# Attention with a feed-forward branch on eight cores: a separate event for the joined row maxima, later feed-forward mixes, and subtractions moved from VectorE to GpSimd

**Profile.** How to read it: one execution, slowest core, us unless ns; L and a number is a source line. 1 busy time by engine, 2 the same in 40 slices (tenths; PEclk the granted TensorE clock), 3 DMA queues, 4 the chain that set the end, 5 groups by cost and what they waited for, 6 DMA issues and landing times.

```text
span 372.9 us, 6067 instructions; the slowest of 8 cores (366.6 to 372.9 us)
## 1 busy us (share of the span) xinstructions
PE 343.8 (92%) x1723; PEld 234.1 (63%) x1723; DVE 247.0 (66%) x543; ACT 166.0 (45%) x331; POOL 266.4 (71%) x352
## 2 busy tenths in 40 slices
PE   6888799989989999999999999999997999979994
PEld 2556478745656676757675767576854756665652
DVE  3869973388459836984698469846966666834642
ACT  1440622544255426542655264526454653518441
POOL 7646627768867987787779767976798567672770
PEclk9999989989999999999999999999999999989999
DMA  6884387001950294029501950194039400000002
GB/s 145 253 219 125 92 180 190 2 0 31 228 139 0 66 215 92 0 51 218 127 4 29 229 110 0 21 223 99 0 104 224 99 0 2 1 0 2 0 28 85
DMA packets 18672, 33.89 MB, mean 91 GB/s; under 512 B 4048, under 2 KB 11216, under 8 KB 18640
## 3 DMA queue, kind: packets, MB, share of 16 engines
q1 hardware_dynamic: 17632, 32.28, 37.2%
q10 hardware_dynamic: 1008, 1.23, 1.3%
HBM read 7.22 MB, written 1.05 MB: 22 GB/s over the span
## 4 chain that ended last, share of the span: by engine, by line
PE 69%; DVE 8%; DMA 7%; SPq 5%; issue 4%; POOL 3%; ACT 2%; ACTq 1%; DVEq 0%
PE y_ps L652 15%; PE g_ps L618 9%; PE st_ps L638 8%; PE st_ps L639 7%; PE g_ps L587 7%; PE g_ps L684 6%; DMA k<-parts 5%; PE g_ps L599 4%; PE g_ps L659 4%; DMA out_acc<-x 2%; PE g_ps L694 2%; SPq L525 2%; DVE parts L967 2%; PE g_ps L702 2%; PE g_ps L710 2%
## 5 line engine op out<-in xcount | busy, mean ns | idle before, releaser
L1131 POOL TENSOR_TENSOR acc_sb<-acc_sb,p_sb 128x512 f32<-128x512 f32 (+3 forms) x154 | 153.0, 1025 | 28.9 <-PE y_ps L652 28.9
L853 ACT ACTIVATE p_sb<-st_ps 128x512 f32<-128x512 f32 (+3 forms) x160 | 73.7, 468 | 106.6 <-PE st_ps L639 93.5
L638 PE MATMUL st_ps<-q,k 128*128 128x512 f32 (+1 forms) x192 | 75.7, 395 | 1.3 <-ACT p_sb L853 1.0
L618 PE MATMUL g_ps<-k,q 128*128 128x384 f32 (+3 forms) x192 | 63.1, 374 | 7.3 <-DMA k<-parts 3.2
L1008 DVE CUSTOM_DVE_ANT_0 masked<-g_ps,mask_b 128x256 bf16<-128x256 f32 (+3 forms) x128 | 61.0, 499 | 9.7 <-PE g_ps L618 8.9
L639 PE MATMUL st_ps<-q,k 65*128 65x512 f32 (+1 forms) x192 | 67.5, 352 | 0.0
L1012 DVE TENSOR_REDUCE far_low<-g_ps 128x1 f32<-128x384 f32 (+1 forms) x64 | 41.7, 651 | 24.2 <-PE g_ps L618 24.2
L652 PE MATMUL y_ps<-p_sb,v 128*64 128x512 f32 (+3 forms) x320 | 56.6, 472 | 0.0
L618 PEld LDWEIGHTS g_ps<-k,q 128*128 128x128 f32 (+1 forms) x192 | 35.8, 192 | 30.1 <-issue 15.8
L1118 POOL TENSOR_SCALAR_AFFINE_SELECT p_sb<-p_sb 128x128 f32<-128x128 f32 x112 | 35.1, 329 | 21.4 <-ACT p_sb L853 20.9
L994 DVE TENSOR_TENSOR out_acc<-g_ps,out_acc 128x512 f32<-128x512 f32 x32 | 22.0, 686 | 37.2 <-PE g_ps L684 37.2
(11 more groups left out here) (112 smaller groups left out, 514.4 us busy)
## 6 DMA issues: line engine op xcount, KB each, us to landing
k<-parts SPq DMA_DIRECT2D x84, 128.0 KB, 3.9
q<-parts SPq DMA_DIRECT2D x28, 256.0 KB, 4.1
q<-parts SPq DMA_DIRECT2D x32, 128.0 KB, 3.7
w_raw<-wqk SPq DMA_DIRECT2D x7, 256.0 KB, 4.3
out_acc<-x SPq DMA_DIRECT2D x4, 256.0 KB, 5.8
wv_raw<-wv SPq DMA_DIRECT2D x4, 256.0 KB, 5.4
wo_sb<-wo SPq DMA_DIRECT2D x1, 1024.0 KB, 6.4
k<-parts SPq DMA_DIRECT2D x16, 64.0 KB, 2.5
```

What stands on the lines that cost most here:

```text
L618: done(e, mm(g[:, 0:width], q_sb[s][0:rows, 0, h, P * t:P * t + P], k1[s][0:rows, h, lo:lo + width], start=True, stop=True))
L638: mm(st, k1[s][:, h, P * j:P * j + P], q_sb[s][:, 0, h, q], start=True, stop=False)
L853: A(probs(e.n), st_ps[e.n % 2][:, c0:HALF], ACT.Exp, scale=SCALE).then_inc(S["exp_done"], 1)
L1131: tt(a, a, probs(e.n), ALU.add).then_inc(S["acc_done"], 1)
```

**Starting point.**

| what | value |
|---|---|
| time, median of 3 runs | 375.3 us (373.99 to 376.14) |
| the profiled execution | 374.62 us, span of its slowest core 372.9 us |
| spans of the eight cores | 366.6 to 372.9 us, mean granted clock 0.982 to 0.991 |
| TensorE busy | 343.8 us, 92% of the span |
| GpSimd busy | 266.4 us, 71% |
| VectorE busy | 247.0 us, 66% |
| ScalarE busy | 166.0 us, 45% |
| costliest lines on the chain that ended last | P.V 15%, coarse q.k for the maxima 9%, the two score matmuls 8% and 7% |

**Reference program.**

```python
xn = layernorm(x)                                  # x: 8 x 1024 x 256, float32
q, k, v = split_heads(xn @ W_in.T + b_in)          # 16 heads of 64
q, k = rope(q), rope(k)
att = softmax(causal(q @ k.T / 8))
attn = (att @ v) @ W_out.T + b_out
# feed-forward branch, x_prev is xn moved down one token
xr = mu_r * xn + (1 - mu_r) * x_prev
xk = mu_k * xn + (1 - mu_k) * x_prev
ffn = sigmoid(xr @ W_r) * (square(relu(xk @ W_k)) @ W_v)
out = x + attn + ffn
```

**Modification.** The joining of the far maxima becomes an event of its own ("join"), directly behind the last maxima; before, VectorE did it in the event that transposes them, one event group later. The output projection of the first quarter moves behind P.V in step 1. The feed-forward mixes (ffs, ffx) and what follows them move by half a step to a step, and the exponential and the logarithm of the gate become two events. Unit 1's subtractions ("lo") move from VectorE to GpSimd with a semaphore of their own, as does that of unit 2's weights; the second subtraction of values' weights and the lo events of unit 1's first half move into unit 0's steps. VectorE normalises all four tiles of the first half. The rows of ones are set by GpSimd behind the first weights' subtraction. Some events of unit 1 and unit 0 change their step.

```diff
--- before.py
+++ after.py
@@ -115,6 +115,10 @@
     return [("mt", dict(far=1, u=u))]
 
 
+def joined(u):
+    return [("join", dict(u=u))]
+
+
 def values(k, u):
     return [("vproj", dict(k=k, u=u))]
 
@@ -150,8 +154,7 @@
         at[2, "a"] += far_row(u)
         if nxt < NP:
             at[2, "a"] += [("operands", dict(u=nxt, part=1)), ("operands_rest", dict(u=nxt))]
-        at[1, "a"] += out_project(0, prev)
-        at[1, "b"] += visit(prev, 9, 10, 11) + visit(u, 0) + acc(prev, 9, 10, 11) + acc(u, 1)
+        at[1, "b"] += joined(u) + visit(prev, 9, 10, 11) + visit(u, 0) + acc(prev, 9, 10, 11) + acc(u, 1) + out_project(0, prev)
         at[3, "b"] += row_sums(1, prev)
         at[2, "b"] += out_project(1, prev)
         at[5, "a"] += out_project(2, prev)
@@ -166,7 +169,7 @@
     if after < NP:
         at[2, "a" if u else "c"] += project(0, 0, after)
         at[3, "a"] += project(0, 1, after) + turn(0, after)
-        at[(6, "c") if u else (7, "a")] += split(0, after)[:2]
+        at[6, "c"] += split(0, after)[:2]
         at[7, "b"] += project(1, 0, after)
         at[8, "a"] += project(1, 1, after) + turn(1, after)
         at[7, "b"] += split(0, after)[2:]
@@ -181,17 +184,19 @@
         at[8, "c"] += [("wvhi", dict(u=third))]
         at[9, "a"] += [("wvlo", dict(u=third))]
     if u == 0:
-        at[1, "c"] += split(1, 1)[:1]
+        at[0, "c"] += [("wvlo", dict(u=2))]
+        at[1, "c"] += split(0, 1)[1:] + split(1, 1)[:1]
         at[2, "c"] += split(1, 1)[1:]
         for s, first, count in ((0, 8, 5), (1, 13, 5), (2, 18, 6)):
             at[s, "a"] += maxima(0, first, count // 2)
             at[s, "b"] += maxima(0, first + count // 2, count - count // 2)
         for s in range(4):
             at[s + 2, "c"] += values(s, 2)
+        at[2, "c"] = joined(0) + at[2, "c"]
         at[3, "a"] = far_row(0) + at[3, "a"]
         at[2, "c"] += [("operands", dict(u=1, part=h)) for h in range(2)] + [("operands_rest", dict(u=1))]
     if nxt < NP:
-        counts = (0, 0, 0, 0, 4, 3, 2, 2, 2, 3, 2, 2)
+        counts = (0, 0, 0, 0, 4, 1, 3, 3, 2, 3, 2, 2) if u == 1 else (0, 0, 0, 0, 4, 3, 2, 2, 2, 3, 2, 2)
         done = 0
         for s, count in enumerate(counts):
             mine = maxima(nxt, done, count)
@@ -211,9 +216,9 @@
     if u == NP - 2:
         for f, s in ((1, 4), (2, 8), (3, 11)):
             at[s, "a"] += ffn(f, "xsum")
-    for f, first in enumerate((0, 6, 12, 17)):
-        for kind, part, behind, place in (("ffs", 1, 0, "b"), ("ffs", 0, 0, "c"), ("ffx", 1, 1, "a"), ("ffx", 0, 1, "c"), ("ffk", 0, 2, "b"),
-                                          ("ffr", 0, 3, "a"), ("ffe", 0, 4, "a"), ("ffd", 0, 4, "c"), ("ffg", 0, 5, "b"), ("ffv", 0, 6, "a")):
+    for f, first in enumerate((0, 6, 12, 16)):
+        for kind, part, behind, place in (("ffs", 1, 0, "c"), ("ffs", 0, 1, "c"), ("ffx", 1, 2, "c"), ("ffx", 0, 3, "a"), ("ffk", 0, 3, "b"),
+                                          ("ffr", 0, 4, "a"), ("ffe", 0, 5, "b"), ("ffl", 0, 6, "a"), ("ffd", 0, 6, "a"), ("ffg", 0, 6, "c"), ("ffv", 0, 7, "b")):
             s = first + behind - STEPS * (u - NP + 2)
             if 0 <= s < STEPS:
                 at[s, place] += [(kind, dict(f=f, part=part))]
@@ -231,7 +236,7 @@
     lo = lambda half, u: split(half, u)[1:]
     ev = [("xload", dict(q=q)) for q in range(4)] + [("first_loads", {})]
     ev += [("stats", dict(q=0)), ("stats", dict(q=1)), ("ln", dict(half=0))]
-    ev += [("stats", dict(q=2)), ("stats", dict(q=3)), ("whi", dict(u=0)), ("wlo", dict(u=0)), ("warm", dict(k=18))]
+    ev += [("stats", dict(q=2)), ("stats", dict(q=3)), ("whi", dict(u=0)), ("wlo", dict(u=0)), ("row_of_ones", {}), ("warm", dict(k=18))]
     ev += [("xt", dict(half=0, c=c)) for c in range(CK)]
     ev += [("ln", dict(half=1)), ("wvhi", dict(u=0)), ("wvlo", dict(u=0)), ("whi", dict(u=1)), ("wlo", dict(u=1)), ("warm", dict(k=4))]
     ev += project(0, 0, 0) + project(0, 1, 0) + turn(0, 0)
@@ -242,7 +247,7 @@
     ev += turn(0, 1)[:1] + hi(1, 0) + turn(0, 1)[1:] + [("far_rounded", {})]
     ev += [("warm", dict(k=4))] + maxima(0, 0, 8) + lo(1, 0) + project(1, 0, 1) + [("mt", dict(far=0, u=0))] + [("far_rest", {}), ("far_operands", {})]
     ev += project(1, 1, 1) + [("whi", dict(u=2))] + turn(1, 1) + [("wlo", dict(u=2))]
-    ev += values(2, 0) + values(3, 0) + split(0, 1) + [("wvhi", dict(u=2)), ("wvlo", dict(u=2)), ("warm", dict(k=5))]
+    ev += values(2, 0) + values(3, 0) + split(0, 1)[:1] + [("wvhi", dict(u=2)), ("warm", dict(k=5))]
     return ev
 
 
@@ -288,7 +293,7 @@
         s.update({"w_hi_ready" if kind == "whi" else "w_lo_ready": 1})
     s.update({
         "hi": dict(hi_ready=1, hi_first=int(f.get("u") == 0 and f.get("half") == 0)),
-        "lo": dict(lo_ready=f.get("c", 0)),
+        "lo": {"lo_alone" if f.get("u") == 1 else "lo_ready": f.get("c", 0)},
         "operands": {"operands_second" if f.get("part") else "operands_first": 16 * Q_DMAS},
         "operands_rest": dict(operands_lo=16 * LO_DMAS),
         "near_operands": dict(near_hi=16 * 8),
@@ -306,11 +311,13 @@
         "oproj": dict(o_added=1),
         "store": dict(stored=16),
         "max": dict(max_done=1),
-        "mt": dict(max_joined=f.get("far", 0), mrow_copied=1, row_near=32 * (1 - f.get("far", 0)), row_far=32 * f.get("far", 0)),
+        "join": dict(max_joined=1),
+        "mt": dict(mrow_copied=1, row_near=32 * (1 - f.get("far", 0)), row_far=32 * f.get("far", 0)),
         "stats": dict(ln_stats=f.get("q", 0) % 2),
-        "ln": dict(ln_aggr=1, ln_var=1, ln_log=1, ln_rstd=1, xn_ready=1, xn_last=1),
+        "ln": dict(ln_aggr=1, ln_var=1, ln_log=1, ln_rstd=1, xn_ready=1, xn_last=f.get("half", 0)),
         "xb": dict(xb_ready=1),
         "xsum": dict(xT_ready=1),
+        "row_of_ones": dict(row_of_ones=2),
         "xt": dict(x_hi_ready=1, x_lo_ready=1),
         "wload": dict(w_loaded=16),
         "wvload": dict(wv_loaded=16),
@@ -321,7 +328,8 @@
         "ffx": dict(ff_mixed=1),
         "ffk": dict(relu_ready=1, act_ready=1),
         "ffr": dict(sig_split=2),
-        "ffe": dict(sig_exp=1, sig_ln=1),
+        "ffe": dict(sig_exp=1),
+        "ffl": dict(sig_ln=1),
         "ffd": dict(sig_diff=1),
         "ffg": dict(sig_ready=1),
         "ffv": dict(ff_gated=1, ff_added=1),
@@ -468,7 +476,7 @@
         w0_loaded, w1_loaded, wv0_loaded, tables_near, tables_far, small_in, weights_in, consts, zeroed = (
             sem(n) for n in ("w0_loaded", "w1_loaded", "wv0_loaded", "tables_near", "tables_far", "small_in", "weights_in",
                              "consts", "zeroed"))
-        N_SMALL, N_WEIGHTS, N_CONSTS = 3, 2, 5
+        N_SMALL, N_WEIGHTS, N_CONSTS = 3, 2, 3
 
         block = ctx.enter_context(nc.Block())
 
@@ -566,7 +574,8 @@
                 g = job(e)
                 pe.wait_ge(consts, N_CONSTS)
                 pe.wait_ge(S["xn_ready"], e.half + 1)
-                pe.wait_ge(S["xn_last"], e.half + 1)
+                if e.half:
+                    pe.wait_ge(S["xn_last"], 1)
                 for k in range(4):
                     ins = nc.tensor.transpose(g[:, P * k:P * k + P], xn[:, 4 * e.half + k, P * e.c:P * e.c + P], ident[:, :])
                 done(e, ins)
@@ -630,6 +639,7 @@
                 s = e.u % 2
                 if j == 0 and h == 0:
                     wait_operands(pe, e.u, half)
+                    pe.wait_ge(S["row_of_ones"], 2)
                     pe.wait_ge(S["row_far" if half else "row_near"], 32 * (e.u + 1))
                 if e.before("qk_done") >= 2:
                     pe.wait_ge(S["exp_done"], e.before("qk_done") - 1)
@@ -841,7 +851,7 @@
                 half, j, h, c0, _ = geometry(e.n)
                 act.wait_ge(S["qk_done"], e.after("qk_done"))
                 if e.u == 0 and half == 1:
-                    act.wait_ge(S["lo_ready"], 4)
+                    act.wait_ge(S["lo_alone"], 2)
                 if e.u == 0 and e.n == BO_TILE:
                     act.wait_ge(S["xb_ready"], 4)
                 if e.u > 0:
@@ -883,6 +893,8 @@
             def do_ffe(e):
                 act.wait_ge(S["sig_split"], 2 * e.f + 2)
                 A(gate, gate, ACT.Exp).then_inc(S["sig_exp"], 1)
+
+            def do_ffl(e):
                 act.wait_ge(S["sig_exp"], e.f + 1)
                 A(gate, gate, ACT.Ln, bias=1.0).then_inc(S["sig_ln"], 1)
 
@@ -891,7 +903,7 @@
                 A(gate, gate, ACT.Exp).then_inc(S["sig_ready"], 1)
 
             run(act, dict(wvhi=do_wvhi, sum=do_sum, last_sum=do_last_sum, ln=do_ln, xt=do_xt, whi=do_whi, rope=do_rope, hi=do_hi, near_operands=do_near_operands,
-                          far_rounded=do_far_rounded, far_rest=do_far_rest, vproj=do_vproj, spread=do_spread, qk=do_qk, mt=do_mt, ffs=do_ffs, ffk=do_ffk, ffe=do_ffe, ffg=do_ffg))
+                          far_rounded=do_far_rounded, far_rest=do_far_rest, vproj=do_vproj, spread=do_spread, qk=do_qk, mt=do_mt, ffs=do_ffs, ffk=do_ffk, ffe=do_ffe, ffl=do_ffl, ffg=do_ffg))
 
```

(47 more changed lines are left out.)

**Outcome.** Faster: a run takes 2.7% less time than it did.

The changed kernel took 365.2 us (median of 4 runs, 364.2 to 365.9) beside 375.5 us for the kernel before on the same chip: ratio 0.9729, interval 0.9691 to 0.9767, 10.2 us less. The profiled execution of the changed kernel took 365.93 us; the spans of its cores are 359.2 to 363.4 us. TensorE is as busy as before (344.3 us) in a shorter span, 95% instead of 92%.

The account below looks back on a forecast made before the run. TensorE, busy for 92% of the span, was taken to bound the kernel. Terms in us: 4 + 2 + 2 + 1 - 0.9 - 2 - 1 = 5 off 375.3, forecast 370.2 us, range 366 to 375.

Parts of the forecast that it names:

- the first unit: Unit 0: 2 us back from subtractions ahead of far maxima and rope products on VectorE, 2 us lost to GpSimd's five added subtractions.
- the clock: Fewer pauses of TensorE may spare low clock such as the 0.84 at 80 to 90 us: 1 us back.
- The join: Late units with mixes: the join as its own event ahead of delayed mixes returns about 4 of TensorE's 4.9 us wait.
- The strongest rival: GpSimd's 6.5 us of new work delays unit 1's operands, TensorE idles and loses clock: 378 us; slower was given 0.10.
- The first projection: First output projection, six units: behind P.V it waits less for a bank; perhaps 2 of 3.5 us back.
- The start: Memset of the rows of ones behind the weights' subtraction delays GpSimd's normalisation of the second half: 0.9 us lost.

**Why the direction was right and the size half of what was measured.**

The prediction was 370.2 us, range 366 to 375, by a sum of 5 us; the kernel took 365.2 us, 10.2 us less than before by the ratio (0.9729, 0.9691 to 0.9767). The time lies just below the range. Two steps of the sum failed most: the first unit was counted as a net of nothing, and gave 5.2 us, 1.8 of them by clock; the clock was counted as 1 us, and gave 1.9 over the whole span (3.7 us back in the places of the long waits, some lost again at the start and the end).

**The main cause.** In two places VectorE's queue held work that nobody yet needed ahead of work that TensorE waited for, and behind most of these pauses TensorE's clock also fell to 1.2 GHz. The places are the first unit, where subtractions for the next unit stood ahead of the reduction of the first far row maxima, and the last two units, where a pair of feed-forward mixes stood ahead of the join of the far maxima. Taking only the first unit's part of the change made the kernel before 7.1 us faster (ratio 0.9812, 0.9768 to 0.9857). Taking only the join, placed directly behind the last maxima, made it 4.7 us faster (0.9874, 0.9818 to 0.9930). Their sum, 11.8 us, covers the 10.2 us; the two were not run together without the rest, and the surplus is within the intervals.

**The join: mechanism right, term too small.** The prediction said that the join stood behind feed-forward mixes and that some 4 of the 4.9 us for which TensorE waited for it would come back. With the join alone moved, and no mix moved, the waits went to 1.2 us (3.7 back), and the stretch from ScalarE's copy of unit 5's far maxima to the end shrank by 6.3 us, from 126.3 to 120.0. The missing 2.6 us are the clock: 2.6 us were lost to low clock from 270 to 345 us before, none with the join alone. The prediction credited the mixes' delay too; it gave nothing, since the stretch is 120.8 us with mixes and projection moved too, and 121.2 with the whole change but the projection in front. Waits of 0.9 us for ScalarE and 0.8 for GpSimd stand there in exchange.

**The first unit: the term that failed most.** The prediction counted 2 us back for VectorE and 2 us against for GpSimd, a net of nothing. Measured with that part alone, from ScalarE's copy of unit 0's near maxima to that of unit 1's far maxima: 61.1 us before, 55.9 after. TensorE's waits of 2.1 us for the first far maxima (far_low) and 1.7 us for rope products became 0 and 0.5 us, and the clock's cost from 35 to 100 us fell from 2.0 to 0.2 us: 3.3 + 1.8 = 5.1 of the 5.2. Two errors lie in the term. The two waits were visible and were halved without a reason in the rows. And GpSimd's added load was priced by its busy share in a window that the load does not reach (9.63 of 10 us from 80 to 90): the five subtractions run from 41.6 to 53.0 us, where GpSimd was busy for 9.0 of 20 us before (40 to 60 us) and for 17.0 after. Nor was GpSimd what TensorE waited for: from 30 to 90 us of the changed kernel the view of waits shows TensorE waiting for it on no core, though on the slowest core it is busy for 10.00 us from 80 to 90. The strongest rival, that GpSimd's 6.5 us of new work would delay unit 1's operands and end the kernel at 378 us, fails for that reason: the stretch to unit 1's far maxima became shorter, 37.1 us instead of 38.6. The engine matters as well as the place: with unit 1's subtractions on VectorE at their new place the pause was still 1.4 us, the stretch to unit 0's far row 21.1 us instead of 19.0, and the kernel took 367.7 us (ratio 0.9796, 0.9738 to 0.9853).

**The clock as 1 us.** The prediction counted 1 us for all low clock, from one window at 0.84. In the kernel before, from 35 to 345 us, each core has the same four long pauses of TensorE, of 1.7 to 2.7 us (for the first far maxima, for rope products, and twice for the join); 20 of these 32 were followed by a stretch at a granted clock of 0.50, usually of 3.4 us. From 35 to 100 and from 270 to 345 us this cost 4.6 us as means over the cores (2.0 + 2.6), and the changed kernel still loses 0.9 there. At the start it added 1.4 us (1.0 up to 35 us before, 2.4 after) and at the end 0.4, so the whole gain by clock is 1.9 us (5.6 and 3.7). The Trainium skill, "TensorE: Matmul & The Clock Gate", section "What's actually happening", says that the array's clock is gated by how busy TensorE has recently been and that its states are 1.2 and 2.4 GHz. By that rule the trace agrees in the main: 0.50 right behind the pause of 2.65 us, 1.00 in the same place when the pause was at most 0.7 us; but two cores of the changed kernel also show a stretch at 0.81, at about 25 to 40 us. The length of a single pause does not decide alone: on three cores of the changed kernel the clock fell at about 280.5 us, behind waits of 0.90 and 0.77 us of which the second began 1.4 us after the first; with unit 1's subtractions back on VectorE it fell behind a pause of 1.43 us on all eight cores; and with the projection in front again it stayed at 1.00 on all eight, behind pauses of 0.9 to 1.43 us at the same place near 280 us.

**The first projection: 2 us forecast, 0.7 measured by the stretches.** The prediction had the projection of the previous unit wait less for a bank when it stands behind P.V. Its wait of 0.7 us per unit did vanish, but a wait of 0.3 us for the next bank took its place, the middle units gained 0.8 us in three, and between units 1's and 2's far rows the move cost 0.9 us: on cores that do not wait for k's transfer there, 36.9 to 37.3 us with the projection in front and 38.1 behind. With the projection in front again the kernel took 366.3 us (0.9752, 0.9700 to 0.9804), not to be told from the change.

**The start: 0.9 us forecast; the delay was real and larger, and came by VectorE.** The prediction had the memsets of the rows of ones, put behind the first weights' subtraction, delay GpSimd's normalisation of the second half by standing ahead of it on GpSimd. In the profile of the changed kernel it never had to wait for their end in GpSimd's own order: on the slowest core they ended at 13.03 us, and it began at 15.89. (With the projection in front again and with unit 1's subtractions back on VectorE, which have the same start, it did so on four and on two cores: it began 0.1 us behind the memsets and 1.3 us behind VectorE's tiles of that half, which it followed by 0.1 us in the kernel before.) What the work on GpSimd held up were instructions of VectorE. On three of eight cores VectorE's normalisation of the first half, four tiles, took 3.94 us where it takes 1.38 elsewhere, with GpSimd's subtraction and memset running beside it, and TensorE waited 4.5 to 4.8 us for it (0.7 to 2.0 before). With the old start it took 1.14 us for three tiles on every core. On the other five the memsets ran beside a small instruction of VectorE on which the second half depends (tensor_scalar, 128x4): it took 1.09 to 1.88 us instead of 0.17, ended within 0.03 us of the memsets, and on three of these cores TensorE then waited 1.9 to 2.3 us for GpSimd's tile of the second half (0.3 to 0.4 before). The second half's normalisation on GpSimd began 2.4 us later than before, as medians over the cores (15.5 and 13.1 us). The Trainium skill, "SBUF — State Buffer", section "Who interferes with whom", says that tensor_scalar on VectorE can run in a mode that needs the ports it shares with GpSimd, and that whichever comes second is blocked until the other ends. The trace agrees in that the first half is delayed only on cores where GpSimd's subtraction began before VectorE's third tile had ended (7.60 us on core 3, where the third tile began at 7.62; 10.03 on core 7, behind the normalisation). In time it couldn't be resolved: with the old start put back the kernel took 366.0 us (0.9738, 0.9692 to 0.9784), and the first near row varies by some 2 us between kernels with the same start (31.9 to 33.7 us with the old one, 33.4 to 35.8 with the new).

**What stays open:** how the first unit's gain divides between unit 1's subtractions, that of unit 2's weights and the shifted places, beyond the 2.1 us for unit 1's subtractions on the other engine (21.1 and 19.0 us); the price of the start, which was tried and is too small for the interval; what brought the stretch at 0.81 on two cores; and why pauses of the same length are followed by a low clock in one place and not in another.

**What to carry to other kernels.**

Where an engine takes its work in a fixed order, look at each wait of the bounding engine for what stood in the releaser's queue just ahead of the awaited instruction; if nobody needs that yet, move it behind or to another engine, and price the wait in full, plus the stretch of low clock where the rows show one behind it. Price work added to another engine by whether the bounding engine waits for it, in the window where the work will run, not by its busy share elsewhere. Look also at what the added work runs beside: at the start it slowed instructions of VectorE that did not depend on it. A wait that only passes on to the next consumer of the same bank is worth the difference of the two waits, not the wait.

**What the runs showed of the hardware.**

In the kernel before, a pause of TensorE of 2.65 us was followed by about 3.4 us at half clock on seven of eight cores, and four projection matmuls behind it took 1.91 us instead of 1.13. A pause of 1.43 us was followed by half clock on all eight cores in one kernel (unit 1's subtractions back on VectorE) and by none in another (projection in front again, core 4). Four tensor_scalar tiles of 128x256 on VectorE took 1.38 us alone and 3.94 us when a subtraction and a memset of GpSimd began beside them, and one of 128x4 took up to 1.88 us beside a memset of GpSimd instead of 0.17.
